# Narrow attention on Trainium2: the probabilities' scaling on POOL, three buffers, and another order of scores, values and output copies

### Which function is being tuned?

```python
q, k, v = heads of 16 features each          # [16, 16, 64, 16]
scores = einsum('bhqd,bhkd->bhqk', q, k) / sqrt(16)
scores = scores * mod                        # a gate per token and head, already in q here
probs = softmax(scores, axis=-1)
ctx = einsum('bhqk,bhkd->bqhd', probs, v)    # 64 x 256 for each batch
```

### What was edited?

The scaling of the probabilities goes from VectorE to POOL, between its two layouts. The probabilities get three buffers in turn. TensorE makes the scores two batches ahead, behind the values' projection in place of in front of the transposes, and no longer waits inside the projection. VectorE's output copy of a batch comes one batch later.

```diff
@@ -1717,7 +1717,7 @@
     xb = [c.sb(f"n_x{i}", [P, DC, 2, S], F32, scratch_scope) for i in range(2)]
     q_diag = [c.sb(f"n_qd{i}", [P, DC, 2, S], F32, scratch_scope) for i in range(2)]
     v2 = [c.sb(f"n_v{i}", [P, D], F32, scratch_scope) for i in range(2)]
-    probs = [c.sb(f"n_p{i}", [P, pairs, S], F32, scratch_scope) for i in range(2)]
+    probs = [c.sb(f"n_p{i}", [P, pairs, S], F32, scratch_scope) for i in range(3)]
     probs_t = c.sb("n_pt", [P, BANK], F32, scratch_scope)
     neg_max = c.sb("n_nm", [P, 2, pairs], F32, scratch_scope)
     row_sum = c.sb("n_rs", [P, 2, pairs], F32, scratch_scope)
@@ -1741,13 +1741,19 @@
         def twice(b, half):
             pool.tensor_copy(xb[half][:], bc(c.xn_feat[:, :, S * b:S * (b + 1)], 2, 2)).then_inc(x_twice, 1)
 
+        def scale_probs(b, half):
+            pool.wait_ge(inv_done, b + 1)
+            pool.tensor_tensor(probs[b % 3][:], probs[b % 3][:], bc(row_sum[:, half, :], 2, S), ALU.mult)\
+                .then_inc(probs_ready, 1)
+
         def body(b, half):
-            if b + 2 >= B:
-                return
-            pool.wait_ge(scores_done, b + 1)
-            diagonal(b + 2, half)
-            pool.wait_ge(v_done, b + 1)
-            twice(b + 2, half)
+            if b + 2 < B:
+                pool.wait_ge(scores_done, b + 1)
+                diagonal(b + 2, half)
+            scale_probs(b, half)
+            if b + 2 < B:
+                pool.wait_ge(v_done, b + 1)
+                twice(b + 2, half)
 
         for b in range(2):
             diagonal(b, b)
@@ -1767,12 +1773,10 @@
                                     k_all[rows, m, S * b:S * (b + 1)], start=True, stop=True)
             ins.then_inc(scores_done, 1)
 
-        def project_v(b, half, before_last=lambda: None):
+        def project_v(b, half):
             pe.wait_ge(x_twice, b + 1)
             wait_free(pe, v_moved, b)
             for k in range(DC):
-                if k == DC - 1:
-                    before_last()
                 ins = pe.matmul(c.psum[:, V_BANK, 0:D], xb[half][:, k, :, :].rearrange("p a s -> p (a s)"),
                                 v_w[:, k, :], start=(k == 0), stop=(k == DC - 1))
             ins.then_inc(v_done, 1)
@@ -1782,7 +1786,7 @@
             wait_free(pe, pt_moved, b)
             for u in range(pairs // 2):
                 ins = pe.transpose(c.psum[:, TURN_BANK, u * P:(u + 1) * P],
-                                   probs[half][:, 2 * u:2 * u + 2, :].rearrange("p t k -> p (t k)"),
+                                   probs[b % 3][:, 2 * u:2 * u + 2, :].rearrange("p t k -> p (t k)"),
                                    c.identity[:])
             ins.then_inc(turned, 1)
 
@@ -1802,13 +1806,13 @@
             ins.then_inc(pv_done, 1)
 
         def body(b, half):
-            if b + 1 < B:
-                scores(b + 1, 1 - half)
-            if b == 0:
-                project_v(b, half)
-            else:
+            if b:
                 turn(b - 1, 1 - half)
-                project_v(b, half, before_last=lambda: values_ready(b - 1))
+            project_v(b, half)
+            if b + 2 < B:
+                scores(b + 2, half)
+            if b:
+                values_ready(b - 1)
                 values(b - 1, 1 - half)
 
         if start:
@@ -1816,6 +1820,7 @@
                 pe.wait_ge(sem, value)
             scores(0, 0)
             return
+        scores(1, 1)
         for b in range(B):
             body(b, b % 2)
         turn(B - 1, 1)
@@ -1828,7 +1833,7 @@
 
         def exps(b, half):
             act.wait_ge(shifted, b + 1)
-            act.activation(probs[half][:], probs[half][:], ACT.Exp).then_inc(exp_done, 1)
+            act.activation(probs[b % 3][:], probs[b % 3][:], ACT.Exp).then_inc(exp_done, 1)
 
         def move_v(b, half):
             act.wait_ge(v_done, b + 1)
@@ -1868,26 +1873,23 @@
 
         def softmax(b, half):
             src = c.psum[:, 0:rows_of, 0:DC * S]
-            dst = probs[half][:].rearrange("p (i m) k -> p i m k", m=DC)
+            dst = probs[b % 3][:].rearrange("p (i m) k -> p i m k", m=DC)
             dve.wait_ge(scores_done, b + 1)
             dve.tensor_reduce(neg_max[:, half, :].rearrange("p (i m) -> p i m", m=DC),
                               src.rearrange("p i (m k) -> p i m k", m=DC), AX.X, ALU.max, negate=True)\
                .then_inc(max_done, 1)
             dve.wait_ge(max_done, b + 1)
 
-            wait_free(dve, turned, b - 1)
+            wait_free(dve, turned, b - 2)
             dve.tensor_tensor(dst, src.rearrange("p i (m k) -> p i m k", m=DC),
                               bc(neg_max[:, half, :].rearrange("p (i m) -> p i m", m=DC), 3, S), ALU.add)\
                .then_inc(shifted, 1)
 
         def normalize(b, half):
             dve.wait_ge(exp_done, b + 1)
-            dve.tensor_reduce(row_sum[:, half, :], probs[half][:], AX.X, ALU.add).then_inc(sum_done, 1)
+            dve.tensor_reduce(row_sum[:, half, :], probs[b % 3][:], AX.X, ALU.add).then_inc(sum_done, 1)
             dve.wait_ge(sum_done, b + 1)
             dve.reciprocal(row_sum[:, half, :], row_sum[:, half, :]).then_inc(inv_done, 1)
-            dve.wait_ge(inv_done, b + 1)
-            dve.tensor_tensor(probs[half][:], probs[half][:], bc(row_sum[:, half, :], 2, S), ALU.mult)\
-               .then_inc(probs_ready, 1)
 
         def move_o(b):
             src = c.psum[:, O_BANK:O_BANK + DC, 0:P].rearrange("p m (h q) -> p m h q", h=2)
@@ -1899,12 +1901,13 @@
             if b + 1 < B:
                 softmax(b + 1, 1 - half)
             normalize(b, half)
-            if b:
-                move_o(b - 1)
+            if b >= 2:
+                move_o(b - 2)
 
         softmax(0, 0)
         for b in range(B):
             body(b, b % 2)
+        move_o(B - 2)
         move_o(B - 1)
 
     s.start = lambda pe: tensor(pe, True)
```

### What does the profiler show before the change?

How to read it: one execution, slowest core, us unless ns; L and a number is a source line. 1 busy time by engine, 2 the same in 40 slices (tenths; PEclk the granted TensorE clock), 3 DMA queues, 4 the chain that set the end, 5 groups by cost and what they waited for, 6 DMA issues and landing times.

```text
span 779.9 us, 19449 instructions
## 1 busy us (share of the span) xinstructions
PE 721.9 (93%) x7678; PEld 532.3 (68%) x7678; DVE 535.0 (69%) x1195; ACT 404.0 (52%) x1030; POOL 267.9 (34%) x331
## 2 busy tenths in 40 slices
PE   9899999989999999999888999998988889998997
PEld 4788888757777778857755767676455455556997
DVE  6587778734655553689865888886849954348677
ACT  3567766543333333075666777774346654334563
POOL 4556688172211420030025556631013300700351
PEclk9999999999999999999999999999999999999999
DMA  5501113021000201012301111340000000000011
GB/s 172 162 30 42 30 37 129 1 77 39 25 25 26 85 1 55 1 42 72 104 14 37 34 42 42 117 137 1 1 1 2 1 2 2 21 2 2 14 47 54
DMA packets 26050, 33.74 MB, mean 43 GB/s; under 512 B 3809, under 2 KB 17265, under 8 KB 25970
## 3 DMA queue, kind: packets, MB, share of 16 engines
q1 hardware_dynamic: 25970, 32.63, 13.5%
HBM read 31.55 MB, written 1.05 MB: 42 GB/s over the span
## 4 chain that ended last, share of the span: by engine, by line
PE 65%; ACT 15%; DVE 15%; issue 3%; DMA 1%; POOL 0%; SPq 0%; DVEq 0%; ACTq 0%; POOLq 0%
ACT L1p L983 8%; PE psum L1349 6%; PE psum L72 5%; PE psum L73 5%; PE psum L74 5%; PE psum L1320 4%; PE psum L517 3%; PE psum L413 3%; PE psum L895 3%; PE psum L2038 3%; PE psum L885 3%; PE psum L908 2%; PE psum L1334 2%; PE psum L834 2%; PE psum L1375 2%
## 5 line engine op out<-in xcount | busy, mean ns | idle before, releaser
L983 ACT ACTIVATE L0p<-psum,L0nm 128x256 f32<-128x256 f32 x128 | 59.0, 473 | 39.6 <-DVE L0nm L1022 39.6
L983 ACT ACTIVATE L1p<-psum,L1nm 128x256 f32<-128x256 f32 x128 | 59.0, 473 | 32.3 <-DVE L1nm L1022 32.3
L1547 DVE TENSOR_REDUCE a_nm<-psum 128x8 f32<-128x512 f32 x16 | 11.0, 685 | 53.3 <-PE psum L1383 53.3
L1022 DVE TENSOR_REDUCE L1nm<-psum 128x1 f32<-128x256 f32 (+1 forms) x96 | 42.8, 501 | 6.5 <-PE psum L885 6.3
L1022 DVE TENSOR_REDUCE L0nm<-psum 128x1 f32<-128x256 f32 (+1 forms) x96 | 42.8, 501 | 1.4 <-PE psum L885 1.4
L1274 POOL TENSOR_TENSOR a_w_high<-ahead_ctx,ones 128x512 fp32r<-128x512 f32 x7 | 9.1, 1294 | 74.9 <-DMA ahead_ctx<-in_L_attn_pos 74.9
L1349 PEld LDWEIGHTS psum<-ahead_ctx,a_xp 128*128 128x128 f32 x256 | 29.2, 192 | 6.3 <-issue 3.2
L895 PE MATMUL psum<-identity,L1p 128*128 128x128 f32 x256 | 33.2, 273 | 0.0
L895 PE MATMUL psum<-identity,L0p 128*128 128x128 f32 x256 | 33.2, 273 | 0.0
L2621 DVE SCALAR_TENSOR_TENSOR x_tok<-psum,m_prob,x_tok 128x256 f32<-128x256 f32 x64 | 26.9, 475 | 8.0 <-PE psum L74 8.0
L80 PE MATMUL psum<-ones_bf 128*128 128x512 bf16 x130 | 31.3, 395 | 1.0 <-POOL ones_bf L164 1.0
(11 more groups left out here) (353 smaller groups left out, 2245.8 us busy)
## 6 DMA issues: line engine op xcount, KB each, us to landing
L0ctx<-in_ctx SPq DMA_DIRECT2D x16, 256.0 KB, 2.6
ahead_ctx<-in_ctx SPq DMA_DIRECT2D x16, 256.0 KB, 2.7
L1ctx<-in_ctx SPq DMA_DIRECT2D x16, 256.0 KB, 2.6
ahead_ctx<-in_L_attn_w SPq DMA_DIRECT2D x8, 385.5 KB, 3.0
f_raw<-in_w_t SPq DMA_DIRECT2D x8, 256.0 KB, 3.6
x_tok<-in_x SPq DMA_DIRECT2D x2, 512.0 KB, 4.6
a_wo<-in_L_attn_out_kernel SPq DMA_DIRECT2D x1, 1024.0 KB, 7.0
m_up_raw<-in_L_ffn_W SPq DMA_DIRECT2D x8, 128.0 KB, 2.4
```

Source lines behind the costliest of these rows:

```text
L983: ins = act.activation(probs[slot][:, i, :], c.psum[:, i, 0:NKV], ACT.Exp, bias=neg_max[:, slot, i:i + 1], accum_out=row_sum[:, slot, i:i ...
L1022: dve.tensor_reduce(neg_max[:, n % 2, low:high], c.psum[:, low:high, 0:NKV], AX.X, ALU.max, negate=True).then_inc(max_done, 1)
```

### How long did it take before?

| what | value |
| --- | --- |
| time, median of 3 runs | 783.64 us (781.08 to 785.57) |
| the profiled execution | 781.98 us, its span 779.9 us |
| granted TensorE clock, mean | 0.995 of full speed |
| busy in the whole span: PE / DVE / ACT / POOL | 93% / 69% / 52% / 34% |
| first and last scaling of probabilities on DVE (L1889), 16 in all | start at 579.6 and 628.9 us |
| DVE, L1889: 128x512 | 16 times, 691 to 966 ns |
| DVE, L1895, output copy: 128x128 | 16 times, 336 to 353 ns |
| POOL, L1742, input laid out twice: 128x256 | 16 times, 396 to 398 ns |

### Did it help?

Faster: a run takes 0.83% less time than it did.

| | before | after |
| --- | --- | --- |
| time, median | 783.62 us (781.08 to 785.57, 8 runs) | 777.75 us (774.36 to 780.15, 8 runs) |
| ratio, 95% interval | 1 | 0.9917 (0.9896 to 0.9937) |
| the profiled execution, its span | 781.98 us, 779.9 us | 780.15 us, 777.9 us |
| granted TensorE clock, mean of that execution | 0.995 | 0.987 |
| the stage, from its first scores to the next stage's first scores | 572.19 to 631.92: 59.7 us | 574.38 to 628.15: 53.8 us |

The change made the kernel 5.9 us faster between the medians, 0.8%. (In later series the kernel before had medians of 782.1 us in 25 runs and 782.5 in 17; against the first of these the gain is 4.4 us.) In the two profiled executions the changed stage is 6.0 us shorter: 6.4 us between the first and the last scaling, less 0.4 us behind the last one.

What follows compares the result with a forecast made beforehand. The prediction took a loop of waits over two batches as the bound, falling from 3.41 to about 2.95 us a batch: 5.0 us saved over fifteen batches, less 0.6 for the last scaling, net 4.4, giving 779.2 us (776.3 to 782.8).

Steps and rivals of the forecast that it cites:

- The old bound: Stage before the change: a loop of waits over two batches, 6.82 us, 3.41 a batch, sets the pace.
- The new loop: Changed stage: transposes, whole projection, scores to scaling, POOL's scaling; two batches in 6.0 us, about 2.95 a batch.
- its four terms: In the new loop: transposes 0.66, whole projection 1.13, start of scores to start of scaling 2.95, POOL's scaling 1.27 us.
- fifteen full periods: First to last scaling: 15 x 2.95 makes 44.3 us against 49.3 before, saving 5.0 us.
- The last scaling, which lies bare: End of the stage: the last scaling takes 0.6 us longer on POOL, leaving a net gain of 4.4 us.
- The way to the other side: POOL's scaling, stretched to 2.2 us by VectorE's remaining work, bounds the stage: 3.5 to 3.7 us a batch, about 787 us; little weight.

### Why was the prediction right, and where it was short?

**What the outcome rests on.** The kernel went from 783.6 to 777.8 us, because a loop of waits over two batches, through VectorE, TensorE and one more engine (ScalarE before, POOL after), fell from 6.82 to 5.62 us, and because VectorE's load, which would have been the next limit at 3.32 us a batch, fell with it to about 2.4 (15.36 us busy in 18). The prediction said 779.2 us by this mechanism, and the range of 776.3 to 782.8 us holds the result. The scaling on POOL, TensorE's order and the later copy are all needed: with the scaling put back on VectorE alone the kernel took 783.4 us, with TensorE's old order alone 808.5 (part of it from a stage at half clock), with the old place of the output copy alone 785.8, and POOL's scaling with its three buffers, added to the kernel before, gave 784.8. The kernel before took 782.1 us in the series of these four: the last three are slower than it, the last by little more than its interval, and the first is the same. The third buffer was in all of them, so its own share is not shown.

**The old bound.** "The stage runs at the pace of a loop over two batches" held. VectorE was also the fullest engine of the stage (50.9 us busy in 59.75, 85%, where TensorE had 81%), and a reader of busy shares alone would have relieved it and stopped there. That was run, with the scaling moved to POOL and nothing reordered: 3.47 us a batch against 3.41 before. The Trainium skill (Perfetto Trace Analysis, Identifying the Most-Contended Engine) says to optimize the engine of highest occupancy first. Here that step alone won nothing, and became worth 5.6 us (783.4 against 777.8, medians) once the loop was cut.

**The new loop.** The prediction laid it through transposes, whole projection, scores, softmax, sum, inverse and POOL's scaling, two batches long, and the trace shows exactly that. One more POOL pass of 1.04 us in front of each scaling made it 1.12 us longer and the kernel 7.7 us slower than the changed one, which confirms it.

**What was mis-sized: the loop's length.** I put it at 6.0 us and took 2.95 a batch; it was 5.62, 2.81 a batch, which makes 2.1 us in fifteen batches. Two terms were too large. The projection counts with 0.87 us in the chain, as the scores start before its last matmul has ended, and not with the 1.13 that the timeline gives it from first start to last end. POOL's scaling took 1.04 us in place of the 1.27 of another POOL pass of the same shape. (The 6.0 was said to hold the handoffs, but its four terms alone fill it; the handoffs around POOL's pass, 0.07 and 0.04 us, took a little of the error back.)

**What was left out: the ends.** The forecast took fifteen full periods for the changed kernel, but for the kernel before the measured 49.35 us, which is less than fifteen times 3.41, 51.2. The gaps at the start and the end of the stage are shorter than the period, the last one most: 1.9 us before. They are shorter in the changed kernel too. With TensorE at full clock its first and last scaling were 40.4 us apart, where fifteen times 2.81 makes 42.2. This left 1.8 us of the saving out. The last scaling, which lies bare, was put at 0.6 us longer and was 0.4.

**What was missed: the clock.** Full-clock arithmetic gives a saving of 8.2 us in the stage (59.7 less 51.5). The change lost 2.3 of it in the profiled execution, the slowest of eight: from 583.5 to 590.7 us TensorE was granted 0.53 of full speed, the lower level of 1.2 GHz for nearly all of it, and the projection took up to 1.71 us of the chain in place of 0.87. Ahead of that TensorE had stood still for 0.57 us and for 1.19 us; the second wait was 0.79 us in the kernel before, and POOL's slower first scaling lengthened it. With these waits filled by products that nobody reads the clock stayed at 2.4 GHz in the profiled execution, the mean granted clock was 0.993 to 0.996 in six runs where the change had 0.987 to 0.995 in eight, and the kernel took 775.4 us. So the waits are the likely cause, but they do not decide it alone: POOL's scaling added to the kernel before made the same two waits, and that execution kept full clock. What else it takes stays open, and so does how often the clock falls there.

The times of single runs fit, though they do not show where in the launch a run lost its clock. Their means, sorted by the mean granted clock of the run (25 runs before, 8 after; the clocks that occur in both):

| mean granted clock | before | after |
| --- | --- | --- |
| 0.989 | 786.2 us (3 runs) | 778.8 us (3 runs) |
| 0.991 | 785.0 us (4 runs) | 777.0 us (1 run) |
| 0.993 | 783.4 us (4 runs) | 775.8 us (2 runs) |

At the same clock the change saves 7.4 to 8.0 us. Between the medians it is 4.4 us against the 782.1 us of these 25 runs, as they ran at 0.995 on average and the changed kernel at 0.991; it is 5.9 against the 783.6 us of the first series. The Trainium skill (TensorE: Matmul & The Clock Gate, What's actually happening) calls the throttled level the default, which activity releases; the trace agrees with two levels, 0.50 and 1.00 of full speed in its rows.

**The sum.** Between the first and the last scaling I forecast a saving of 5.0 us, and 6.4 were measured. The loop adds 2.1 and the ends 1.8, and the clock takes 2.5 (42.9 in place of 40.4). The errors went against each other. That 779.2 us lies so near to 777.8 is therefore in part luck.

**The way to the other side did not come.** I had priced a POOL pass that VectorE's remaining work stretches to 2.2 us. All sixteen took 1.041 to 1.043 us, and the layout that had been stretched to 1.09 us before now took 0.61 each time. The stretched ones had met VectorE's scaling, a pass with both operands in SBUF, and the change takes exactly that pass away. The Trainium skill (GPSIMD Engine Reference, Key points) says that POOL shares its SBUF interfaces with VectorE and contends with VectorE's instructions that have two SBUF inputs. The trace agrees: with the scaling alone put back on VectorE it took 0.69 to 1.06 us, and where it met POOL's layout both took longer at times (0.87 us for the scaling at 600.45, 1.06 for the layout at 600.74).

### What carries over to other kernels?

When a pipeline of several engines repeats with a fixed period, follow the chain of waits until it meets the same instruction again and divide by the batches passed; that loop, and each engine's own load, are separate limits, and a change pays only as far as it lowers the highest of them. A pass moved off a full engine can be worth nothing until an order or a buffer elsewhere cuts the loop, and a later copy can cost far more than it saves if the order in front of it is not changed as well. When summing a new loop, take from a run of dependent matmuls the distance from one start to the next start and not the length of the row, and look at where the change leaves TensorE idle at the start of a stage.

### What did the runs show of the hardware?

- TensorE's granted clock fell to half behind short waits, in some executions. In the changed kernel it fell after waits of 0.57 and 1.19 us and came back after about 7 us. Behind the same two waits it fell with TensorE's old order put back and with the output copy put back, and with one more POOL pass it fell during the second wait, 2.31 us long. With POOL's scaling added to the kernel before the two waits were the same, and the clock stayed at 1.00. With the scaling put back on VectorE the second wait was 0.79 us, and the clock fell only behind a later one of 1.39 us. The kernel before, with 0.57 and 0.79 us, kept 1.00. What decides between these stays open.
- Once down, the clock can stay down. With TensorE's old order it stayed at 0.50 through the stage (17.2 us busy in 20, at products that half clock makes longer), and the kernel took 808.5 us. With the output copy put back it came back and then kept 1.00 through batches in which TensorE was busy for 6.9 us in 10. Why it came back in the one and not in the other stays open.
- POOL's 128x512 product of two float32 operands took 1.04 us when the second was one value repeated over 64 elements, both for the row sums and for ones, and 1.27 us where the second was a 128x128 tile repeated and the output rounded (fp32r). VectorE needs 0.69 us for the scaling, so the ratio is 1.5. The Trainium skill (GPSIMD Engine Reference, Elementwise — side-by-side cycle accounting) gives 1.96 for an addition of 2048 elements; the measured rows decide here. Which of the two differences between the POOL passes makes the 0.23 us was not tried.
